# A two-layer graph network: the edge product and the node stage move to other sweeps

**Profiler page.** One profiled execution on the slowest core, in us unless ns is written; L12 is line 12 of the kernel. 1 busy time (PEld: TensorE's weight loads), 2 busy tenths in 40 slices (PEclk: granted clock), 3 DMA queues, 4 the chain that ended last, 5 costly groups with the idle time before them and its releaser, 6 DMA issues. The chain is left out here.

```text
span 4711.2 us, 72968 instructions
## 1 busy us (share of the span) xinstructions
PE 3054.1 (65%) x20056; PEld 2809.9 (60%) x20057; DVE 1865.5 (40%) x5996; ACT 1313.3 (28%) x2114; POOL 3162.9 (67%) x3343
## 2 busy tenths in 40 slices
PE   2466666556665666664746777676767777777774
PEld 1466566556665666663326767676666666766664
DVE  3111111111111111114545666666666666666643
ACT  4111111111111111113633343343333343434324
POOL 0677777777777777770037777777777777777730
PEclk9666666666666666667877787788888787888776
DMA  4455445555455545542334444444444444444423
GB/s 123 150 159 159 148 152 159 159 159 157 144 158 159 159 144 156 159 141 64 102 101 115 125 122 117 113 127 121 118 124 116 124 116 123 117 126 118 121 61 101
DMA packets 364892, 614.69 MB, mean 130 GB/s; under 512 B 109604, under 2 KB 237335, under 8 KB 339624
## 3 DMA queue, kind: packets, MB, share of 16 engines
q1 hardware_dynamic: 237284, 298.04, 22.2%
q0 software_dynamic: 100352, 205.72, 16.9%
q10 hardware_dynamic: 27076, 109.29, 5.6%
HBM read 477.54 MB, written 135.23 MB: 130 GB/s over the span
## 5 line engine op out<-in xcount | busy, mean ns | idle before, releaser
L506 POOL DMA_INDIRECT attention_t<-source_rows,attention_idx x1568 | 1587.9, 1013 | 463.4 <-issue 447.7
L506 POOL DMA_INDIRECT gin_hs<-h_rows,gin_idx x1568 | 1506.7, 961 | 463.1 <-issue 463.0
L583 PE MATMUL gin_sums<-gin_hot,gin_hs 128*128 128x40 f32 x3136 | 686.6, 413 | 763.7 <-DMA gin_hs<-h_rows,gin_idx 763.7
L583 PEld LDWEIGHTS gin_sums<-gin_hot,gin_hs 128*128 128x128 f32 x3136 | 672.5, 330 | 781.8 <-issue 725.0
L629 DVE TENSOR_TENSOR acc<-acc,gin_sums 128x40 f32 x784 | 154.5, 197 | 1760.7 <-PE gin_sums L583 1670.3
L602 ACT ACTIVATE gin_ews<-gin_ew_ps 128x512 f32<-128x512 f32 x392 | 234.1, 597 | 1768.3 <-PE gin_ew_ps L572 1768.0
L988 PE MATMUL attention_tT_ps<-ident,attention_t 128*128 128x128 f32 x1568 | 366.5, 378 | 385.4 <-ACT attention_t L1079 385.4
L572 PE MATMUL gin_ew_ps<-gin_wt_edge,gin_evT 128*128 128x128 f32 x3136 | 566.2, 363 | 7.6 <-DMA gin_evT<-in_edge_attr_cols 7.6
L572 PEld LDWEIGHTS gin_ew_ps<-gin_wt_edge,gin_evT 128*128 128x128 f32 x3136 | 554.1, 277 | 8.9 <-DMA gin_evT<-in_edge_attr_cols 8.8
L988 PEld LDWEIGHTS attention_tT_ps<-ident,attention_t 128*128 128x128 f32 x1568 | 266.9, 199 | 421.8 <-issue 367.1
L1003 PE MATMUL attention_sc_q<-attention_qw,attention_tT 128*128 x3136 | 515.6, 325 | 1.2
(11 more groups left out here) (137 smaller groups left out, 2958.2 us busy)
## 6 DMA issues: line engine op xcount, KB each, us to landing
gin_evT<-in_edge_attr_cols SPq DMA_DIRECT2D x98, 1024.0 KB, 6.6
edge_products<-gin_ews ACTq DMA_DIRECT2D x98, 1024.0 KB
attention_ews<-edge_products SPq DMA_DIRECT2D x392, 256.0 KB
gin_hs<-h_rows,gin_idx POOLq DMA_INDIRECT x1568
attention_t<-source_rows,attention_idx POOLq DMA_INDIRECT x1568
attention_qw<-qk_cols SPq DMA_DIRECT2D x98, 160.0 KB
attention_cw<-qk_bias_cols SPq DMA_DIRECT2D x98, 132.0 KB
attention_fade<-fades SPq DMA_DIRECT2D x98, 132.0 KB
```

Source lines behind the costliest of these rows:

```text
L506: gp.indirect_dma_start(out=out[:, k, :], out_offset=None, in_=rows[:, :], compute_op=op, in_offset=bass.IndirectOffsetOnAxis(ap=idx[:, k: ...
L583: mm = pe.matmul(sums[j][:, b * WIN:(b + 1) * WIN], hs[bk.k][:, k, :], hot[j][:, k, :], start=(k % SUB == 0), stop=(k % SUB == SUB - 1))
```

**Timings so far.**

| what | value |
|---|---|
| time, median of 3 runs | 4691.19 us (4682.67 to 4695.08) |
| profiled execution: its own time, its span | 4713.18 us, 4711.2 us |
| busy share PE, PEld, DVE, ACT, POOL | 65%, 60%, 40%, 28%, 67% |
| granted TensorE clock, mean | 0.729 |
| gathers of the first sweep, of the second | 1568 x 961 ns, 1568 x 1013 ns |
| moved to and from HBM | 477.54 MB read, 135.23 MB written |

**Reference program.**

```python
h = relu(layernorm(x))
z = (1 + eps) * h + segment_sum(h[src], dst)
x = x + relu(relu(z @ W1 + b1) @ W2 + b2)              # layer 0
h2 = relu(layernorm(x))
hn = layernorm(h2) * gamma + beta
t = gelu(concat([hn[src], edge_attr], 1) @ Wt + bt)    # layer 1, one row per edge
attn = sum((t @ Wk + bk) * (hn[dst] @ Wq + bq), -1) * edge_weight / sqrt(128)
e = exp(attn - segment_max(attn, dst)[dst])
a = e / (segment_sum(e, dst)[dst] + 1e-16)
out = x + h2 + gelu(segment_sum(a * (t @ Wv + bv), dst))
```

**Patch.** The edge product moves from the first sweep into the second. There TensorE turns each quarter of the gathered raw rows into one PSUM bank and adds the product of the edge features (now loaded in this sweep, turned as they are stored) on top in the same bank; the gelu reads that bank, and TensorE turns its result back for the sums. The stored edge products, their reload and VectorE's addition go.

The node stage moves into the first sweep: each chunk's step takes two tiles of 128 nodes, whose sums are complete by then, through the weights, two and three steps behind the gather. The normalised own rows are made from x there too and added by a second matmul. `node_norm` goes as a stage of its own: chunks 0 to 3 gather rows of x, which are normalised after they have landed, and the normalised rows that the later chunks gather are written during steps 0 and 1. The tables and the constants become one `head`, and the barriers between the stages become fewer.

```diff
+            gp.wait_ge(idx_in, 16)
+            gather_chunk(gp, g["idx0"], a["x"], hs0, g["raw0_in"])
...
+                    def step(f, bk, p1, p2, r4, a5):
+                        if f and f.at != 0:
+                            if f.at == 3:
+                                gp.wait_ge(w["tables"], 7)
+                            if f.at == RAW:
+                                for u in range(2):
+                                    gp.wait_ge(h_out[u], 16 * (GROUPS // 2))
+                            wait(gp, idx_in[f.k], landed(f) // (16 * COLS) * 16 if f.at is not None else 16 * (f.g + (1 if f.k else 0)))
                             wait(gp, sums_ready, f.c - 3)
-                            hold(gp, g, held, f.c)
-                            gather_chunk(gp, idx[f.k], h0, hs[f.k], gathered[f.k])
-                    over_chunks(gp, step)
+                            hold(gp, g, held, f.c - 1)
+                            gather_chunk(gp, idx[f.k], a["x"] if f.at is not None and f.at < RAW else h0, hs[f.k], gathered[f.k])
+                    over_stages(gp, step, 6, MID_PEEL)
+                    gp.wait_ge(sums_ready, NCH - 1)
+                    gather_chunk(gp, g["idx0"], a["x"], hs0, raw0_again)
+                    gp.wait_ge(raw0_again, 16 * COLS)
...
+                    def first_product(m):
+                        at = spot(pe, u_reg, g, m.c)
+                        wait(pe, added, (m.c + 1) * BPC)
+                        wait(pe, s["u_sb"], m.c)
+                        pe.matmul(u_ps, W["W1"][:, :], g["acc"][:, bass.ds(at, MW)], start=True, stop=False)
+                        wait(pe, s["zT"], m.c + 1)
+                        pe.matmul(u_ps, W["W1"][:, :], zT[:, :], start=False, stop=True).then_inc(s["u_ps"], 1)
+                    def turn_own(m):
+                        wait(pe, s["h0n"], (m.c + 1) * MT)
+                        wait(pe, s["zT"], m.c)
+                        for t in range(MT):
+                            mm = pe.transpose(z_ps[:, t * P:(t + 1) * P], h0n[:, t, :], g["ident"][:, :])
+                        mm.then_inc(s["z_ps"], 1)
+                    def second_product(m):
+                        wait(pe, s["u_sb"], m.c + 1)
+                        wait(pe, s["y_sb"], m.c)
+                        for t in range(MT):
+                            mm = pe.matmul(y_ps[:, t * P:(t + 1) * P], u[:, t * P:(t + 1) * P], W["W2"][:, :],
+                                           start=True, stop=True)
+                        mm.then_inc(s["y_ps"], 1)
+                    def turn(m):
+                        wait(pe, s["hn"], (m.c + 1) * MT)
+                        wait(pe, s["hT"], m.c)
+                        for t in range(MT):
+                            mm = pe.transpose(t_ps[:, t * P:(t + 1) * P], hn[:, t, :], g["ident"][:, :])
+                        mm.then_inc(s["t_ps"], 1)
+                    def by_source(m):
+                        wait(pe, s["hT"], m.c + 1)
+                        wait(pe, s["a_sb"], m.c)
+                        for t in range(MT):
+                            mm = pe.matmul(a_ps[:, t * P:(t + 1) * P], hT[:, t * P:(t + 1) * P], W["Wt"][:, :],
+                                           start=True, stop=True)
+                        mm.then_inc(s["a_ps"], 1)
+                        wait(pe, s["q_sb"], m.c)
+                        pe.matmul(q_ps, W["Wq"][:, :], hT[:, :], start=True, stop=True).then_inc(s["q_ps"], 1)
+                    def by_target(m):
+                        wait(pe, s["q_sb"], m.c + 1)
+                        wait(pe, s["c_sb"], m.c)
+                        pe.matmul(k_ps, W["WkT"][:, :], q[:, :], start=True, stop=True)
+                        pe.matmul(c_ps, col["bk"][:, 0:1], q[:, :], start=True, stop=True).then_inc(s["kc_ps"], 1)
+                    def step(f, bk, p1, p2, r4, a5):
+                        if p2:
+                            turn(p2)
+                        if p1:
+                            turn_own(p1)
+                            first_product(p1)
+                            second_product(p1)
+                        if p2:
+                            by_source(p2)
+                            by_target(p2)
                         if bk:
                             add_rows(bk)
-                    over_chunks(pe, step)
+                    over_stages(pe, step, 6, MID_PEEL)
...
+                    def edge_rows(n):
+                        deviation(act, mr, sr, n, g, COLS)
+                        act.wait_ge(sr["shift"], n + 1)
+                        for k in range(COLS):
+                            act.activation(hs[n][:, k, :], hs[n][:, k, :], ACT.Relu, bias=mr["shift"][:, k:k + 1],
+                                           scale=mr["rstd"][:, k:k + 1]).then_inc(rows_normed, 1)
...
+                    def edge_rows(n):
+                        wait(v, gathered[n], 16 * COLS if n else 0)
+                        moments(v, hs[n], mr, sr, n, w["tables"], COLS)
+                        wait(v, rows_normed, COLS * n)
+                        scales(v, mr, sr, n)
...
+                        for half in range(2):
+                            wait(sp, s["pre_ps"], QUADS * (c - 1) + 2 * half + 2)
+                            sp.dma_start(evT[half][:, :],
+                                         a["edge_attr_cols"][bass.ds(c, 1), :, half * CHUNK // 2:(half + 1) * CHUNK // 2].rearrange(
+                                             "a d e -> d (a e)")).then_inc(ev_in[half], 16)
...
+                    def turn_rows(f, q):
+                        c, h, j = f.c, f.h, f.j
+                        wait(pe, gathered[f.k][q], 64 * (f.g + 1))
+                        wait(pe, s["tT_sb"], QUADS * c + q)
+                        for k in range(4):
+                            pe.matmul(pre_ps[:, k * P:(k + 1) * P], t[f.k][:, 4 * q + k, :], g["ident"][:, :], is_transpose=True,
+                                      start=(k == 0), stop=False, skip_group_check=True)
+                        if q % 2 == 0:
+                            wait(pe, ev_in[q // 2], 16 * (c + 1))
+                        pe.matmul(pre_ps[:, :], w_edge[:, :], evT[q // 2][:, 512 * (q % 2):512 * (q % 2 + 1)],
+                                  start=False, stop=True, skip_group_check=True).then_inc(s["pre_ps"], 1)
                     def turn_gelu(f, q):
-                        c, h, j = f.c, f.h, f.j
-                        wait(pe, s["t_sb"], QUADS * c + q + 1)
-                        wait(pe, s["tT_sb"], QUADS * c + q - 1)
+                        c = f.c
+                        wait(pe, s["tT_sb"], QUADS * c + q + 1)
+                        wait(pe, s["t_sb"], QUADS * c + q)
                         for k in range(4):
-                            mm = pe.transpose(tT_ps[q % 2][:, k * P:(k + 1) * P], t[f.k][:, 4 * q + k, :], g["ident"][:, :])
-                        mm.then_inc(s["tT_ps"], 1)
+                            mm = pe.transpose(t_ps[:, k * P:(k + 1) * P], tT[q % 2][:, k * P:(k + 1) * P], g["ident"][:, :])
+                        mm.then_inc(s["t_ps"], 1)
...
-                            turn_gelu(f, 0)
+                            turn_rows(f, 0)
                         if mid:
                             turn_scores(mid)
                         if f:
-                            turn_gelu(f, 1)
+                            turn_rows(f, 1)
+                            turn_gelu(f, 0)
                             scores(f, 0)
                         if mid:
                             spread_maxima(mid)
                         if f:
+                            turn_rows(f, 2)
+                            turn_gelu(f, 1)
+                            scores(f, 1)
+                            turn_rows(f, 3)
                             turn_gelu(f, 2)
-                            scores(f, 1)
+                            scores(f, 2)
                             turn_gelu(f, 3)
-                            scores(f, 2)
                             scores(f, 3)
...
-                        wait(act, s["summed"], QUADS * f.c + q + 1)
-                        x = t[f.k][:, 4 * q:4 * q + 4, :]
-                        act.activation(x, x, ACT.Gelu).then_inc(s["t_sb"], 1)
-                    def copy_tT(f, q):
-                        wait(act, s["tT_ps"], QUADS * f.c + q + 1)
+                        wait(act, s["pre_ps"], QUADS * f.c + q + 1)
+                        wait(act, s["t_ps"], QUADS * f.c + q - 1)
                         wait(act, s["sc_q"], QUADS * f.c + q - 1)
-                        act.activation(tT[q % 2][:, :], tT_ps[q % 2][:, :], ACT.Copy).then_inc(s["tT_sb"], 1)
+                        act.activation(tT[q % 2][:, :], pre_ps[:, :], ACT.Gelu).then_inc(s["tT_sb"], 1)
+                    def copy_t(f, q):
+                        wait(act, s["t_ps"], QUADS * f.c + q + 1)
```

(91 more changed lines are left out.)

882 lines of the change are left out of this document (418 added, 464 removed).

**Estimate beforehand.** GpSimd's indirect gathers were to bind both sweeps. From 4691 us: head -90, gap -228, slower first-sweep gathers +27, removed addition -19, lost second-sweep pace +45, sum 4426; predicted 4425 us, from 4345 to 4560.

**Effect.** The kernel now needs 7.1% less time.

| | before | after |
|---|---|---|
| median of 4 executions | 4687.89 us (4682.67 to 4695.08) | 4354.11 us (4352.15 to 4358.65) |
| ratio, 95% interval | | 0.9288 (0.9272 to 0.9304) |
| span of the profiled execution | 4711.2 us | 4356.8 us |
| mean granted TensorE clock | 0.729 | 0.749 |
| read from HBM, written to it | 477.54 MB, 135.23 MB | 382.24 MB, 51.79 MB |

The account below looks back on a forecast made before the run.

Parts of the forecast that it names:

- Bound: Both sweeps: GpSimd's back-to-back indirect gathers were to bind, with TensorE close to full clock in the second sweep.
- Gap, forecast -228: Between the sweeps: 313 us without gathers was to shrink to an estimated 85, a change of -228 us.
- the 85 us estimated for the drain of the last chunks and a reset: Between the sweeps: the part of the 313 us gap estimated to stay after the change.
- Head, forecast -90: Before the first sweep's stored-row gathers: only edge tables stay ahead, fifth chunk at 130 us instead of 220, -90 us.
- the start of the fifth chunk: Head of the kernel: estimated at 130 us, where it stood at 139 + 4 x 20.3 = 220.
- First sweep, forecast +27 for slower gathers: First sweep: extra VectorE work slows gathers by perhaps a third of the 52 ns between the two groups, +27 us.
- Second sweep, forecast -19 + 45: Second sweep: removing VectorE's addition gives back about 19 us; some 45 us of pace is lost as TensorE pays.
- 45 us of pace lost to TensorE: Second sweep: some 45 us lost with TensorE close to full clock and gathers still in the lead.
- the 19 us for the removed addition: Second sweep: taking out VectorE's addition was to give back about 19 us through faster gathers.
- the 52 ns by which the two sweeps' gathers differed: Gathers of before: 961 ns in one group, 1013 in the other; the forecast's basis for VectorE's effect on gathers.
- the 4691 us from which the forecast counted: Whole kernel: the starting time of before to which the forecast's terms were added, giving 4426 us.
- the end: From the second sweep's last gather to the kernel's end: forecast change 0 us.

**Why the prediction was right in direction and bound, and wrong in the size of its terms.**

The forecast was 4425 us, from 4345 to 4560; the kernel took 4354. The main cause of the gain is the stretch between the sweeps in which no gather for a sweep ran: 314 us before, 36 after, so 278 of the 354 us between the two profiled executions.

1. **Bound.** The prediction had both sweeps bound by GpSimd's indirect gathers, and TensorE, with the edge product in the second sweep, near full clock and just under them. That held: the granted clock there went from 0.81 to 1.00 (2.4 GHz), TensorE was busy 18.5 us per chunk (895 us in 822 / 17 = 48.4 chunks) and a chunk took 20.7. "TensorE: Matmul & The Clock Gate" of the Trainium skill, in its section "What's actually happening", has the clock throttled by default and released by activity; the second sweep, with more work and fewer idle stretches, agrees. The first sweep, which lost the product, went from 0.63 to 0.52. The margin was smaller than it looks, though: with a quarter of the gathers left out a chunk still took 20.1 us, GpSimd now waiting for TensorE's weighted sums.

2. **Gap, forecast -228, measured -278.** The step that failed is the 85 us estimated for the drain of the last chunks and a reset: they took 36. The last steps of the first sweep, with the node work in them, ended some 32 us after the last gather of stored rows.

3. **Head, forecast -90, measured -43.** The step that failed is the start of the fifth chunk, the first that gathers stored normalised rows, at 130 us: it started at 178, because GpSimd waited 81 us for those rows. They were written in groups of 7 tiles of 128 nodes, 9.7 us a group, of which VectorE stood 7 us waiting for the load of x; with two buffers a load can't start until an earlier group has been normalised. With four buffers the fifth chunk started at 116 us and the kernel took 4291.6 us, so the estimate was attainable and the depth of the new stage was what I had not read from the diff.

4. **First sweep, forecast +27 for slower gathers, measured +26 from another cause.** The size agrees by accident. The prediction let the extra VectorE work lengthen the gathers; they got no slower (961 to 957 ns) with VectorE at 34% instead of 12%. The 26 us are three waits of GpSimd of 6, 13 and 13 us, less a few ns saved on each gather: normalising the rows of one of the first chunks, which are gathered raw from x, takes 11 us ahead of its sums. With that work done early, on top of the four buffers, the kernel took 4268.0 us, 24 less.

5. **Second sweep, forecast -19 + 45, measured -49.** Two terms were wrong. The first is 45 us of pace lost to TensorE, for which the prediction gave no row. It did not come: leaving the product out gained 13 us, and these lie in shorter gathers (984 to 973 ns) and not in waits for TensorE. The second is the 19 us for the removed addition, which was worth 2.7 times that: the kernel before without it ran 52 us faster (gathers 1013 to 982 ns), and four additions of that size a chunk, put into the new kernel, cost 48 us (984 to 1012 ns), while reductions with one input cost none. I had given the addition 12 ns a gather of the 52 ns by which the two sweeps' gathers differed; it held 31 of them. Gathers with a 128x512 addition of two SBUF inputs as their only company on VectorE took 1147 ns on average, those beside nothing, a reduction, or an addition with one input from PSUM 944. "SBUF — State Buffer" of the Trainium skill, section "Who interferes with whom", states that a VectorE instruction with two inputs in SBUF contends with a GpSimd instruction that reads SBUF, and a reduction never does on trn2; these runs agree, with gathers whose index column lies in SBUF.

The product moved alone gave 39.5 us, less than the 52 of the addition left out alone. In the profiled executions the difference lies outside the second sweep: that took 2018 us with the product in it and 2025 without product and addition, but the first sweep, which the product had left, had gathers of 969 ns against 956.

That the forecast came as near as 71 us is in part luck. The errors had opposite signs: the head gave 47 us less than forecast, the gap 50 more, the second sweep 75 more and the end 10 more, 88 together between the profiled spans. By the medians the kernel came out 71 us under the forecast; the rest is that the profiled execution of before was 22 us above the 4691 us from which the forecast counted, and that of after 5 us above its median. The end is none of the change: other kernels with the end of before took 170 to 178 us there, before's profiled execution 185.

**What to carry to other kernels.**

Look first for time in which the engine that binds has nothing to do; filling it was worth far more here than making its instructions faster. Here a whole stage of node work ran under a gather-bound sweep without slowing its gathers, since the other engines' chain fitted under them; but a stage that is now overlapped needs its own depth of buffers (two instead of four cost 62 us) and its serial part kept off the next step. Keep long VectorE instructions with two SBUF inputs away from indirect gathers, and let TensorE add in PSUM instead.

**What the runs showed of the hardware that was not expected.**

- The granted clock did not follow TensorE's busy share: 734.64 us busy in 1000 went with 0.52 in the first sweep of the changed kernel, and 735.46 with 0.81 in the second sweep of before. Equal busy time is not equal work, since an instruction lasts longer at a lower clock (the score matmuls of the second sweep took 325 ns on average before, at 0.81, and 273 after, at 1.00). In the kernel before with only the product moved, the first sweep had 344 us and 0.50. Why the two differ was not settled.
- The length of a two-input instruction matters more than the number: gathers beside 128x128 additions alone took 980 ns, beside 128x512 additions 1147, beside nothing 944; twelve of the short ones a chunk cost 14 us, four of the long ones 48.
- The first sweep's gathers did not feel VectorE's share going from 12% to 34%: 961 ns before, 957 after. Which instructions VectorE runs beside a gather mattered, and how busy it was didn't: of the 61 us by which the second sweep's gathers of after exceed 945 ns each, 59 lie in the 690 gathers that have a VectorE instruction with two SBUF inputs beside them.
